# Cross queries: the high part ahead of the float copy, and one of its three transfers from GpSimd's queue

**Profile.** The page is one execution under the profiler, slowest core; times in us unless marked ns, Lnnn a source line. Parts: engine busy times, 40 slices in busy tenths (PEclk is TensorE's granted clock), DMA queues, the critical chain, the costliest instruction groups (busy, mean ns, idle before and its releaser), DMA issues.

```text
span 209.6 us, 5784 instructions; the slowest of 8 cores (207.3 to 209.6 us)
## 1 busy us (share of the span) xinstructions
PE 182.1 (87%) x2106; PEld 122.5 (58%) x2106; DVE 156.8 (75%) x508; ACT 127.2 (61%) x257; POOL 86.9 (41%) x189
## 2 busy tenths in 40 slices
PE   5687698888999899979989979989999999999960
PEld 5455585454666566556655645756657656666740
DVE  5775968869968869787687811777973899899883
ACT  2288237687787777858767688668295142825311
POOL 5763882998336477333643050244110232022012
PEclk9999958999999999999999999999999999999997
DMA  3556035312003224033240000000000000000101
GB/s 94 139 165 184 3 96 143 87 33 55 10 23 85 107 68 135 23 82 111 65 120 11 11 7 3 3 2 3 0 0 0 3 2 0 0 0 0 53 2 50
DMA packets 12724, 10.36 MB, mean 49 GB/s; under 512 B 1886, under 2 KB 11992, under 8 KB 12696
## 3 DMA queue, kind: packets, MB, share of 16 engines
q1 hardware_dynamic: 12408, 9.20, 16.1%
q0 software_dynamic: 288, 0.79, 1.3%
HBM read 3.71 MB, written 0.52 MB: 20 GB/s over the span
## 4 chain that ended last, share of the span: by engine, by line
PE 55%; DVE 22%; POOL 8%; issue 6%; ACT 4%; DMA 3%; DVEq 0%; POOLq 0%; ACTq 0%
PE ps L1534 14%; PE ps L1734 9%; PE ps L1866 6%; PE ps L1670 6%; DVE rowmax L1170 5%; PE ps L1815 4%; PE ps L1525 3%; PE ps L1681 3%; POOL tiny L652 3%; PE ps L1530 2%; DMA q_op<-maxT 2%; PE ps L1767 2%; PE ps L1627 1%; DMA k_op<-k_parts 1%; PE ps L1676 1%
## 5 line engine op out<-in xcount | busy, mean ns | idle before, releaser
L1170 DVE TENSOR_REDUCE rowmax<-ps 128x3 f32<-128x384 f32 (+1 forms) x128 | 66.4, 556 | 20.6 <-PE ps L1627 20.5
L877 ACT ACTIVATE probs<-ps 128x384 f32<-128x384 f32 (+2 forms) x120 | 55.7, 512 | 17.9 <-PE ps L1681 17.9
L1627 PE MATMUL ps<-identb,masks 64*128 64x128 bf16 x256 | 33.1, 220 | 0.0
L1681 PE MATMUL ps<-identb,masks 64*128 64x128 bf16 x256 | 32.8, 218 | 0.0
L965 ACT ACTIVATE silu_a<-ps,w_ffn 128x512 f32<-128x512 f32 x17 | 11.6, 683 | 21.1 <-PE ps L1534 21.1
L1866 PEld LDWEIGHTS ps<-w_ffn,hT 128*128 128x128 f32 x144 | 19.1, 191 | 7.1 <-issue 5.3
L1866 PE MATMUL ps<-w_ffn,hT 128*128 128x128 f32 x144 | 20.0, 279 | 0.1
L1670 PE MATMUL ps<-q_op,k_op 64*128 64x256 bf16 x64 | 18.0, 281 | 1.5 <-DVE rowmax L1170 0.7
L1627 PEld LDWEIGHTS ps<-identb,masks 64*128 64x128 bf16 x256 | 18.5, 96 | 0.5
L1681 PEld LDWEIGHTS ps<-identb,masks 64*128 64x128 bf16 x256 | 18.2, 95 | 1.0
L1613 PE MATMUL ps<-xk_op,xq_op 64*128 64x260 bf16 x64 | 17.8, 278 | 0.0
(11 more groups left out here) (212 smaller groups left out, 439.3 us busy)
## 6 DMA issues: line engine op xcount, KB each, us to landing
w_ffn<-w_experts SPq DMA_DIRECT2D x3, 579.0 KB, 4.5
q_op<-q_parts SPq DMA_DIRECT2D x12, 128.0 KB, 2.5
xq_op<-q_parts SPq DMA_DIRECT2D x24, 64.0 KB, 2.1
k_op<-k_parts POOLq DMA_DIRECT2D x6, 128.0 KB, 3.2
k_op<-k_parts SPq DMA_DIRECT2D x6, 128.0 KB, 2.5
wmlp_all<-w_mlp SPq DMA_DIRECT2D x1, 516.0 KB, 3.7
x_all<-x SPq DMA_DIRECT2D x2, 256.0 KB, 3.6
xk_op<-silu_a SPq DMA_DIRECT2D x6, 64.5 KB
```

Of the source, the lines that this page charges most:

```text
L877: act.activation(probs[:, four % 2, k % 4:k % 4 + heads, 0:width], ps[:, score_bank(k):score_bank(k) + heads, 0:width], ACT.Exp).then_inc( ...
L1170: dve.tensor_reduce(rowmax[:, g % 2, :, column_of(h)], scores, AX.X, ALU.max).then_inc(s_max.sem, 1)
L1627: last = pe.matmul(blocks, mask_q[own_rows(h), s], unit_columns(h), start=False, stop=s == 1, skip_group_check=True)
L1681: last = pe.matmul(blocks, mask_k[own_rows(h), s], unit_columns(h), start=False, stop=s == 1, skip_group_check=True)
```

**Starting point.**

- time, median of 3 (lowest to highest): 210.75 us (210.54 to 212.3)
- profiled execution, its own time: 211.44 us
- span in that profile, slowest core (all cores): 209.6 us (207.3 to 209.6)
- TensorE matmul busy: 182.1 us (87%)
- VectorE busy: 156.8 us (75%)
- ScalarE busy: 127.2 us (61%)
- GpSimd busy: 86.9 us (41%)
- chain that ended last: TensorE 55%, VectorE 22%, GpSimd 8%, issue 6%, ScalarE 4%, DMA 3%
- xq_op transfers from SyncE's queue: 24 of 64 KB, median 2.1 us from issue to landing
- k_op transfers from GpSimd's queue: 6 of 128 KB, median 3.2 us from issue to landing
- software DMA queue: 288 packets, 0.79 MB

**Reference program.**

```python
def _attn_ref(hidden_states, encoder_hidden_states, scorer_logits, ...):   # per sequence: S=256, H=128, 16 heads of 8
    x = layer_norm(hidden_states, ln1_g, ln1_b)
    q, k, v = jnp.split(x @ c_attn_w + c_attn_b, 3, axis=-1)
    a = _attn_core(split_heads(q), split_heads(k), split_heads(v), causal_bool=True)
    hidden_states = merge_heads(a) @ attn_proj_w + attn_proj_b + hidden_states
    x = layer_norm(hidden_states, lnx_g, lnx_b)
    q = x @ q_attn_w + q_attn_b                      # the cross queries
    k, v = jnp.split(encoder_hidden_states @ x_kv_w + x_kv_b, 2, axis=-1)
    a = _attn_core(split_heads(q), split_heads(k), split_heads(v), extra_bias=scorer_logits, tril_diag2_additive=True)
    hidden_states = hidden_states + merge_heads(a) @ x_proj_w + x_proj_b
    x = layer_norm(hidden_states, ln2_g, ln2_b)
    return hidden_states + (gelu(x @ fc_w + fc_b) @ mlp_proj_w + mlp_proj_b)

x = x + _layernorm(_attn_ref(_layernorm(x), ...))    # x: (32, 256, 128) float32
x = x + _layernorm(_ffn_ref(_layernorm(x), ...))     # 8 experts, top 2, and a shared one
```

**Change tried.** ScalarE writes the high part of the cross queries first and the float copy second. SyncE issues the high part's transfers for slots 0 and 1; the one for slot 2 is issued by GpSimd, which waits for the high part, ahead of its subtraction. That transfer has a signal of its own, xq_pool, on which ScalarE (before it overwrites the parts in the next unit) and TensorE (before the first query score) wait beside xq_dma. TensorE's wait ahead of the context transposes, which write the bank that the queries are read from, goes by the float copy, now the later of the two passes.

```diff
--- before.py
+++ after.py
@@ -55,6 +55,7 @@
     PLACES = SIDE // HD
     HEADS = H // 2
     Q_SLOTS = [(0, 1, 3), (3, 1, 2), (5, 1, 1)]
+    ON_SYNC, ON_POOL = (0, 1, 2), 2
     K_SLOTS = [(1, 2, 3), (2, 2, 2), (0, 1, 1)]
     BIAS_SLOT, MAX_SLOT = 6, 7
     XW = 130
@@ -247,7 +248,7 @@
         sk_dma = [signal(f"sk_dma_{j}", 16 * 6) for j in range(PAIRS)]
 
 
-        xq_ps, xq_dma = signal("xq_ps", 1), signal("xq_dma", 16 * 6)
+        xq_ps, xq_dma, xq_pool = signal("xq_ps", 1), signal("xq_dma", 16 * 5), signal("xq_pool", 16)
         x2T_ps, x2T_sb = signal("x2T_ps", 1), signal("x2T_sb", 1)
 
 
@@ -516,7 +517,7 @@
             def cross_part(made, u, n):
                 j, _, c = place(u)
                 sp.wait_ge(*made.done(u))
-                slots(xq_op[:, j, :, c:c + T], xq_parts[:, n, c:c + T], Q_SLOTS[n], xq_dma)
+                slots(xq_op[:, j, :, c:c + T], xq_parts[:, n, c:c + T], ON_SYNC if n == 0 else Q_SLOTS[n], xq_dma)
 
             def max_rows(r):
                 g, half = divmod(r, 2)
@@ -647,6 +648,13 @@
                 for slot in range(first, first + step * count, step):
                     pool.dma_start(k_op[slot::PLACES, A], k_parts[:, A, n]).then_inc(sk_dma[A].sem, 16)
 
+            def third_high_part(u):
+                j, _, c = place(u)
+                if u == 0:
+                    pool.wait_ge(filled.sem, XQ_FILLED)
+                pool.wait_ge(*xq.hi.done(u))
+                pool.dma_start(xq_op[ON_POOL::PLACES, j, :, c:c + T], xq_parts[:, 0, c:c + T]).then_inc(xq_pool.sem, 16)
+
             def rsqrt(var_ready, var, out_, out_ready):
                 pool.wait_ge(*var_ready)
                 pool.tensor_tensor(out_, var, half_neg[:, 0:var.shape[-1]], ALU.pow).then_inc(out_ready.sem, 1)
@@ -764,6 +772,7 @@
             for g in range(1, LAST):
                 if 2 <= g < UNITS + 2:
                     cross_input(g - 2)
+                    third_high_part(g - 2)
                     middle_part(pool, xq, xqf, xqr, xq_parts, g - 2, place(g)[2], T)
                 elif g >= UNITS + 2:
                     mlp_input(g - UNITS - 2)
@@ -908,13 +917,14 @@
                 c = place(u)[2]
                 if u:
                     act.wait_ge(*xq_dma.done(u - 1))
+                    act.wait_ge(*xq_pool.done(u - 1))
                 else:
                     act.wait_ge(*sq_dma[B2ND].done(0))
                     act.wait_ge(*sq.lo.done(B2ND))
                 act.wait_ge(*xq_ps.done(u))
-                act.activation(xqf[:, c:c + T], way_late(u), ACT.Identity, bias=head_cols[:, BXQS:BXQS + 1]).then_inc(xq.f.sem, 1)
                 act.activation(xq_parts[:, 0, c:c + T], way_late(u), ACT.Identity, bias=head_cols[:, BXQS:BXQS + 1]
                                ).then_inc(xq.hi.sem, 1)
+                act.activation(xqf[:, c:c + T], way_late(u), ACT.Identity, bias=head_cols[:, BXQS:BXQS + 1]).then_inc(xq.f.sem, 1)
 
             def mlp_input(u):
                 if u:
@@ -1590,6 +1600,7 @@
                 j, b, _ = place(g)
                 if h == 0 and cross(g):
                     pe.wait_ge(*xq_dma.done(g - UNITS))
+                    pe.wait_ge(*xq_pool.done(g - UNITS))
                 elif h == 0 and b == 0:
                     pe.wait_ge(*sq_dma[j].done(0))
                     pe.wait_ge(*sk_dma[j].done(0))
@@ -1947,7 +1958,7 @@
                 steps(g, 5, 7)
                 if 2 <= g < UNITS + 2:
 
-                    pe.wait_ge(*xq.hi.done(g - 2))
+                    pe.wait_ge(*xq.f.done(g - 2))
                 elif g >= UNITS + 2:
 
                     pe.wait_ge(*x3T_sb.done(g - 2 - UNITS))
```

**Predicted.** TensorE was taken to bound this stretch. Gaps of 0.8 us in unit three and 0.5 in unit four sum to 1.3 us; some comes back, so 1.1 us off 210.75 gives about 209.7 us, range 208.8 to 211.1.

**Effect.** Run time stayed within half a per cent, down by 0.37%.

The changed kernel took 210.39 us (median of 21 runs), the kernel before, beside it, 211.13 us; the ratio is 0.9963 with a 95% interval of 0.9946 to 0.9980. That is 0.8 us less (0.4 to 1.1).

The account below looks back on a forecast made before the run.

Parts of the forecast that it names:

- within 1%: Whole kernel: measured time stays within 1% of the kernel before, chance 0.79.
- The wait: TensorE at step 13, units three and four: idle 1.04 and 0.78 us is waiting for the last low part, 1.8 us together.
- Nothing is lost in units one and two: TensorE at step 13, first two cross units: no time lost waiting for transfers, so no gain there.
- The gain from GpSimd's issue: SyncE's queue: one of six issues, 0.6 us, taken off; middle and low parts come some 0.15 us later.
- the forecast of near 1.0 us: SyncE's queue, unit three: last low part issued near 1.0 us earlier, because its first issues were slow.
- What comes back: Waits for maxima or exponentials take back some of the 1.3 us, leaving 1.1 us.
- the prediction's sum: TensorE's gaps: about 0.8 us from unit three, 0.5 from unit four, none from the first two, 1.3 us.
- The other side: GpSimd's transfer or issue delays parts and maxima by 0.5 to 1 us in all units; about 212.5 us; over 1% slower 0.08.

**Why the prediction was right, and which of its steps missed.**

The prediction was 209.7 us against 210.75, a gain of 1.1 us with "within 1%" the likeliest; measured were 0.8 us (ratio 0.9963, interval 0.9946 to 0.9980). The main cause of the gain is that ScalarE writes the high part 0.37 us earlier, so that the six transfers of a cross unit (the cross queries of one of a core's four sequences; units 1 to 4) are issued earlier and TensorE waits less for the last of them. That wait stands at step 13 of the 16 head steps, before the first query score that reads the transfers. With that swap alone, all six transfers left on SyncE's queue, the ratio was 0.9960 (0.9933 to 0.9987); with GpSimd's issue alone it was 1.0029 (1.0004 to 1.0055).

**The wait was read rightly.** The prediction took idle times of 1.04 and 0.78 us before the key-score matmul of step 13 in units 3 and 4, which the profile puts down to ScalarE's exponentials, as the wait for the transfers. With only three transfers per unit this idle time was zero on all cores, and with the waits on the transfers doubled the profile named the transfer itself in unit 4 on five of eight cores, with 0.50 to 1.06 us.

**"Nothing is lost in units one and two" does not hold for unit 1.** The prediction read it on the slowest core, core 0. In the same trace of the kernel before four other cores lost 0.68 to 1.37 us in unit 1, where their last transfer landed 3.1 to 3.8 us after its issue and not 2.1. What differs is a packet of the queue that carries instructions. The DMA queues of core 3, whose last transfer was issued at 63.4, in the window 64.0 to 64.5:

```profile
q1 hardware_dynamic: 141, 0.06, 48.3%
q8 instruction: 1, 0.02, 18.0%
```

One packet of 16 KB took 18.0% of sixteen engines in 0.5 us, that is 1.4 us of one engine, and this transfer landed after 3.7 us. On core 0, whose last issue was at 64.4, the packet came in the window 67.0 to 67.5, behind the landing, and the transfer took 2.1 us:

```profile
q8 instruction: 1, 0.02, 11.7%
```

The eight traces of this case have 60 last transfers of a unit in which a 16 KB instruction packet started 0 to 1.4 us after the issue. All 60 landed after 2.5 to 3.8 us, 1.1 to 1.9 us after the packet's end. Eleven more, with a packet that started up to 0.5 us ahead of the issue, landed after 2.1 to 3.2 us. The other 185 took 1.95 to 2.14 us, with one exception of 2.5 us; among them are those with the packet 1.5 us or more behind the issue. In unit 4, where TensorE was idle before step 13 on seven of eight cores of the kernel before, such a packet joined the last transfer on all eight. On core 0 the last issue of unit 4 ended 4.60 us after the first pass, as in unit 2 where nothing was lost, so the gap of 0.78 us that the prediction read there came with the packet, and not from a slow queue.

In unit 1 the changed kernel has no such landing in two traces, the one before has 7 in 16. The kernel with GpSimd's issue but the float copy first lacks them too, and those with all six transfers on SyncE's queue have some (1 core of 8 with the swap alone, 2 of 8 with waits added), so 10 of 32 cores have one with all six on SyncE's queue and 0 of 24 with GpSimd's issue. The packet has not gone, it comes later behind the last transfer, and in the changed kernel it could join the next one. On cores 3 and 7 of its first trace the transfer of the maxima behind it landed after 4.08 and 3.79 us (on core 1 after 1.80), and TensorE waited for it on both; core 3:

```profile
70.08 0.28 PE L1681 MATMUL ps<-q_op,k_op 64*128 64x256 bf16 x1 [0.53 <-DMA q_op<-maxT]
```

Why the packet comes when it does is open; no run moved it alone. So it is not shown either whether the swap is what made such landings fewer in unit 1, where idle time fell from 0.55 to 0.13 us with it. The Trainium skill, in "Runtime: NRT & Kernel Launch", section "Instruction fetch mechanics", says that code comes in 16 KiB blocks and that crossing a block is mostly hidden. The size agrees with half of the large packets of the instruction queue here (on core 0 of the kernel before 17 have 16 KB and 17 have 8 KB); that it is hidden does not hold for a transfer in flight on the same engines.

**The gain from GpSimd's issue was sized wrongly: there was none.** The prediction counted 0.6 us for the issue taken off SyncE's queue and a middle part only 0.15 us later, for a last issue 0.5 to 0.8 us earlier in units one, two and four. GpSimd's issue took 0.61 us and started 0.3 us after the high part was ready, so the subtraction began 1.41 us after ScalarE's first pass where it had begun after 0.97: 0.44 us later (in unit 1, where GpSimd's issue started later still, after 1.66 us). SyncE then waited for the parts, and its last issue ended at 4.38 us in units 2 and 4, 0.3 us earlier (4.69 and 4.74 before), and at 4.63 in unit 1, not earlier at all. With six issues and the swap alone it ended at 4.20 to 4.27 us in units 1 and 4. Only in unit 3 did the forecast of near 1.0 us hold (5.70 to 4.76): the second issue is slow there in both kernels (on core 0 1.6 us each time), and in the changed one most of it falls where the queue would wait for the middle part anyway. On the other hand the maxima come later behind it: in unit 1 TensorE's output projection, the work ahead of step 13, stands 5.51 us after the first pass, before at 5.43. The two sides cancel: whole change 0.9963, swap alone 0.9960, and the stretch from ScalarE's first pass of unit 1 to TensorE's first matmul of the MLP 63.22 and 63.24 us. With GpSimd's issue and the float copy first, idle time at step 13 fell from 1.83 to 0.51 us, and still the stretch took 64.16 us: the projection stood 0.44 us later in unit 1 and 0.17 us later in each of the others.

The Trainium skill, in "DMA: Bandwidth & Descriptors", section "Issuing engine by pattern", puts plain loads and stores on SyncE and calls its path generally faster. The runs agree as far as they go: on the slowest core of the changed kernel GpSimd's transfers landed after 2.3 us (median) and SyncE's after 2.0, and moving the issue to GpSimd without the swap cost 0.3%. That cost is shown above to be GpSimd's own time ahead of the parts.

**What comes back was undersized.** The prediction summed 1.3 us of idle time and gave back 0.2. Per core, idle time at step 13 fell by 1.56 us (1.83 to 0.27), and the stretch only by 0.78. With the wait wholly gone (three transfers per unit) it fell by 1.10 for 1.83, to 62.90 us. What takes it back is the next wait: TensorE's transposes of the maxima wait for GpSimd until 8.7 us after the first pass in any case, so the first 0.3 us of a wait at step 13 is free. Counting only what goes beyond 0.3 us in each unit gives the stretch (means of eight cores, us):

| kernel | idle at step 13, sum | beyond 0.3 us per unit, sum | stretch less 62.90 |
|---|---|---|---|
| before, two traces | 1.83, 1.38 | 1.13, 0.77 | 1.10, 0.73 |
| swap alone | 0.85 | 0.36 | 0.34 |
| waits added, order as before | 1.94 | 1.22 | 1.23 |
| changed, two traces | 0.27, 0.41 | 0.13, 0.15 | 0.32, 0.30 |
| GpSimd's issue, float copy first | 0.51 | 0.21 | 1.26 |

In the first three rows the last two columns agree within 0.04 us. In the last two rows, the kernels with GpSimd's issue, the stretch holds 0.15 to 0.19 us more than that with the high part first (about 0.1 us of it in unit 1 on every core, the rest the waits for the maxima's transfer told above), and 1.05 us more with the float copy first. So the prediction's sum was too small, since the unit 1 waits of other cores were missing, and the return too small as well, and the two errors partly cancelled; that part of the near hit is luck.

**The other side did not come.** The prediction's strongest case against a gain was that GpSimd's issue delays maxima and parts by 0.5 to 1 us, for 212.5 us in all. The delay is real, 0.44 us at the subtraction, and 0.8 us with the float copy first, where it made the kernel 0.3% slower; with the high part first the earlier pass made up for it.

**What to carry to other kernels.**

When several transfers feed one wait, write first the part that starts the row of issues: here a swap of two equal passes moved the whole row 0.37 us forward at no cost that the traces show. Before an issue goes to a compute engine's queue, ask what that engine has to make for the same wait; here 0.61 us of issue, ahead of the subtraction, took back what it gave. Read such a wait on all cores, and look at the wait behind it: what that one would have waited anyway, here 0.3 us each time, is not won. When an idle time shrinks, look also whether the work ahead of it has only moved later.

**Not expected of the hardware.**

- A 16 KB instruction packet takes one DMA engine 0.9 to 1.8 us, and a 64 KB transfer issued 0 to 1.4 us before it landed after 2.5 to 3.8 us instead of 2.0 to 2.1, in 60 cases of 60. Where the only packet at that place had 8 KB and took 0.3 to 0.7 us, the landing stayed at 1.96 to 2.14 us, but for one of 2.5 us. No run moved a packet alone.
- GpSimd's issue of a 64 KB transfer took 0.61 us of its time, about as much as one of SyncE's (mostly 0.53 to 0.60 us, single ones up to 2.0).
- Eleven doubled or added waits made the kernel 0.2% slower (1.0005 to 1.0040); the cause stays open.
